# Expert layers of a hybrid block: first product with the features on the partitions, its weights fetched per tile

## The edit

The first product is turned round. The expert's w1 and w3 are the stationary operand, in three blocks of columns, and the transposed rows are the moving one, so the result has the features on the partitions; the transposes of the gated result and the copy after them are gone. Block 0 is the first 128 features of w1, block 1 those of w3, and block 2 holds the last 48 features of both (w1's at 0, w3's at 64, zeros between). The biases are one value per partition and go into the Silu and into VectorE's operation. The stationary operands stand at static addresses: each tile's block of 128 x 372 fp32 (1,488 bytes a row) is fetched by a DMA with a register in its source into a ring of eight. These blocks are laid out once in DRAM by the background loads during the attention, DRAM to DRAM; they take the place of the loads into SBUF, and the biases are written there as single 4-byte elements. The rows' transposes and the result of w2 each have one PSUM bank where they had two. w2 stays in SBUF, its second part moved to partition 64.

```diff
+LOW = 64
+HIDDEN = 2 * P + LOW + FH
+WROW = HIDDEN + 4
...
-    q = keep.w13[:, :, :, :].rearrange("p e i f -> p (e i f)")[:, 0:TILES * (D + LAT)].rearrange("p (t c) -> p t c", c=D + LAT)
-    k = keep.b13[:, :, :, :].rearrange("p e i f -> p (e i f)")[:, 0:TILES * D].rearrange("p (t c) -> p t c", c=D)
+    q = sb("a_q", [P, TILES, D + LAT])
+    k = sb("a_k", [P, TILES, D])
...
-        out += [(keep.w13[:, e, 0, :], dram["w1"][e].rearrange("e d f -> d e f")),
-                (keep.w13[:, e, 1, :], dram["w3"][e].rearrange("e d f -> d e f")),
-                (keep.b13[:, e, 0, :], dram["b1"][e].partition_broadcast(P)),
-                (keep.b13[:, e, 1, :], dram["b3"][e].partition_broadcast(P)),
+        for i, (w, bias, lo) in enumerate((("w1", "b1", 0), ("w3", "b3", LOW))):
+            out += [(w13[e, :, i * P:(i + 1) * P], dram[w][e, :, 0:P]),
+                    (w13[e, :, 2 * P + lo:2 * P + lo + FH], dram[w][e, :, P:F]),
+                    (w13[e, :, HIDDEN + i], dram[bias][e, 0:P]),
+                    (w13[e, lo:lo + FH, HIDDEN + 2 + i], dram[bias][e, P:F])]
...
 # SyncE, per tile
+            if i >= W_RING:
+                sp.wait_ge(s["a"], i - W_RING + 1)
+            e = sp.value_load(keep.expert[0:1, i:i + 1], min_val=0, max_val=E - 1)
+            sp.dma_start(w13[:, i % W_RING, :], keep.w13[bass.ds(e * P, P), :]).then_inc(w_in[i % W_RING], 16)
...
 # TensorE, per tile
-                nc.tensor.matmul(ps[:, 2 + j % 2, 0:2 * F], xsT[:, j % 3, :], w, start=True, stop=True).then_inc(s["h"], 1)
+                w = w13[:, j % W_RING, :]
+                h = ps[:, 2 + 3 * (j % 2):5 + 3 * (j % 2), 0:P]
+                nc.tensor.matmul(h[:, 0, :], w[:, 0:P], xsT[:, j % 2, :], start=True, stop=True)
+                nc.tensor.matmul(h[0:LOW + FH, 2, :], w[:, 2 * P:HIDDEN], xsT[:, j % 2, :], start=True, stop=True)
+                nc.tensor.matmul(h[:, 1, :], w[:, P:2 * P], xsT[:, j % 2, :], start=True, stop=True).then_inc(s["h"], 1)
...
-                for c in range(2):
-                    mm = nc.tensor.transpose(ps[:, 4 + j % 2, c * P:(c + 1) * P], a[:, j % 2, c * P:(c + 1) * P], keep.ident[:, :])
-                mm.then_inc(s["aT_ps"], 1)
...
+                if j >= 1:
+                    pe.wait_ge(s["y"], j)
                 for c in range(2):
+                    mm = nc.tensor.matmul(ps[:, 1, 0:D], aT[:, j % 2, c, :], w2[:, bass.ds(e * (2 * D) + c * D, D)],
+                                          start=(c == 0), stop=(c == 1))
...
 # ScalarE, per tile
-                nc.scalar.activation(act_h[:, j % 2, :], hg[:, j % 2, 0:F], ACT.Silu).then_inc(s["act_h"], 1)
...
-                nc.scalar.copy(aT[:, j % 2, :], ps[:, 4 + j % 2, 0:2 * P]).then_inc(s["aT"], 1)
+                nc.scalar.activation(sil[:, j % 2, 0, :], h[:, 0, :], ACT.Silu, bias=bias[:, 0:1]).then_inc(s["sil"], 1)
+                nc.scalar.activation(sil[LOW:LOW + FH, j % 2, 1, :], h[0:FH, 2, :], ACT.Silu, bias=bias[0:FH, 2:3]).then_inc(s["sil"], 1)
...
 # VectorE, per tile
-                v.tensor_tensor(hg[:, i % 2, :], ps[:, 2 + i % 2, 0:2 * F], bias, ALU.add).then_inc(s["hg"], 1)
...
-                v.tensor_tensor(a[:, j % 2, 0:F], act_h[:, j % 2, :], hg[:, j % 2, F:2 * F], ALU.mult).then_inc(s["a"], 1)
...
+                v.scalar_tensor_tensor(out=aT[:, i % 2, 0, :], in0=h[:, 1, :], scalar=bias[:, 1:2],
+                                       in1=sil[:, i % 2, 0, :], op0=ALU.add, op1=ALU.mult)
+                dve.wait_ge(s["sil"], 2 * i + 2)
+                v.scalar_tensor_tensor(out=aT[low, i % 2, 1, :], in0=h[low, 2, :], scalar=bias[low, 3:4],
+                                       in1=sil[low, i % 2, 1, :], op0=ALU.add, op1=ALU.mult).then_inc(s["a"], 1)
```

More of the change, by code:

```diff
@@ L497, in sb @@
         return ctx.enter_context(nc.sbuf_tensor(name, shape, dt))
-    keep.w13 = sb("w13", [P, E, 2, F])
-    keep.b13 = sb("b13", [P, E, 2, F])
     keep.w2 = sb("w2", [P, E, 2, D])
@@ L517, in background_loads @@
     half = E // 2
-    out = [(keep.gate_w[:, :], dram["gate_w"]),
+    w13 = keep.w13.rearrange("(e d) c -> e d c", d=P)
+    zeros = dram["slot_rows"][0:E * P, 0:LOW - FH + 2]
+    out = [(keep.w13[:, 2 * P + FH:2 * P + LOW], zeros[:, 0:LOW - FH]),
+           (w13[:, FH:P, HIDDEN + 2], zeros.rearrange("(e d) c -> e d c", d=P)[:, FH:P, LOW - FH]),
+           (w13[:, 0:LOW, HIDDEN + 3], zeros.rearrange("(e d) c -> e d c", d=P)[:, 0:LOW, LOW - FH]),
+           (w13[:, LOW + FH:P, HIDDEN + 3], zeros.rearrange("(e d) c -> e d c", d=P)[:, LOW + FH:P, LOW - FH]),
+           (keep.gate_w[:, :], dram["gate_w"]),
            (keep.gate_b[:, :], dram["gate_b"].partition_broadcast(P)),
@@ L531, in background_loads @@
     for e in (slice(0, half), slice(half, E)):
-        out += [(keep.w13[:, e, 0, :], dram["w1"][e].rearrange("e d f -> d e f")),
-                (keep.w13[:, e, 1, :], dram["w3"][e].rearrange("e d f -> d e f")),
-                (keep.b13[:, e, 0, :], dram["b1"][e].partition_broadcast(P)),
-                (keep.b13[:, e, 1, :], dram["b3"][e].partition_broadcast(P)),
+        for i, (w, bias, lo) in enumerate((("w1", "b1", 0), ("w3", "b3", LOW))):
[3 more added lines that the diff above has]
+                    (w13[e, lo:lo + FH, HIDDEN + 2 + i], dram[bias][e, P:F])]
+        out += [
                 (keep.w2[:, e, 0, :], dram["w2"][e, 0:P, :].rearrange("e f d -> f e d")),
-                (keep.w2[0:FH, e, 1, :], dram["w2"][e, P:F, :].rearrange("e f d -> f e d")),
-                (keep.w2[FH:FH + 1, e, 1, :], dram["b2"][e].unsqueeze(0))]
+                (keep.w2[LOW:LOW + FH, e, 1, :], dram["w2"][e, P:F, :].rearrange("e f d -> f e d")),
+                (keep.w2[LOW + FH:LOW + FH + 1, e, 1, :], dram["b2"][e].unsqueeze(0))]
     out += [(slots[IDLE:SLOTS].rearrange("(a b) c -> a (b c)", a=P), dram["slot_rows"][E * P:].rearrange("(a b) c -> a (b c)", a=P))]
@@ L719, in _ @@
                     sp.wait_ge(s["w2_zero"], 1)
-                sp.dma_start(to, src).then_inc(s["loaded"], 16)
+                with nc.allow_non_contiguous_dma(reason="expert biases, one column each"):
+                    sp.dma_start(to, src).then_inc(s["loaded"], 16)
         sp.wait_ge(s["loaded"], 16 * len(loads))
@@ L1372 @@
 XS_RING = 12
+W_RING = 8
 Y_RING = 4
@@ L1382, in experts @@
     xs = sb("xs", [P, XS_RING, ROW])
[L1383 to L1387, removed]
+    w13 = sb("w13", [P, W_RING, WROW])
+    xsT = sb("xsT", [P, 2, P])
+    sil = sb("sil", [P, 2, 2, P])
+    aT = sb("aT", [P, 2, 2, P])
     y = sb("y", [P, Y_RING, D])
@@ L1390, in experts @@
     ps = ctx.enter_context(nc.psum_tensor(tag + "ps", [P, 8, 512], F32))
-    s = semaphores(nc, ctx, tag + "expert", "chain xs0 xs1 xs2 xs3 xs4 xs5 xs6 xs7 xs8 xs9 xs10 xs11 xT_ps xT h hg act_h a aT_ps aT "
-             "y_ps y sent0 sent1 sent2 sent3 back0 back1 back2 back3 summed combined")
+    s = semaphores(nc, ctx, tag + "expert", "xs0 xs1 xs2 xs3 xs4 xs5 xs6 xs7 xs8 xs9 xs10 xs11 ready xT_ps xT h sil a "
+             "w0 w1 w2 w3 w4 w5 w6 w7 y_ps y sent0 sent1 sent2 sent3 back0 back1 back2 back3 summed combined")
+    w_in = [s[f"w{r}"] for r in range(W_RING)]
     xs_in = [s[f"xs{r}"] for r in range(XS_RING)]
@@ L1439, in _ @@
     def _(pe):
-        which = {0: nc.tensor.value_load(keep.expert[0:1, 0:1], min_val=0, max_val=E - 1)}
-        for i in range(N + 5):
+        which = {}
+        w2 = keep.w2[:, :, :, :].rearrange("p e c d -> p (e c d)")
+        pe.wait_ge(s["ready"], 1)
+        for i in range(N + 3):
             if i < N:
                 pe.wait_ge(xs_in[i % XS_RING], 16 * (i // XS_RING + 1))
[L1445 to L1450, removed]
+                if i >= 1:
+                    pe.wait_ge(s["xT"], i)
+                nc.tensor.transpose(ps[:, 0, 0:P], xs[:, i % XS_RING, 0:D], keep.ident[:, :]).then_inc(s["xT_ps"], 1)
+            if 1 <= i <= N:
+                j = i - 1
+                pe.wait_ge(w_in[j % W_RING], 16 * (j // W_RING + 1))
@@ L1451, in _ @@
                 pe.wait_ge(s["xT"], j + 1)
                 if j >= 2:
-                    pe.wait_ge(s["hg"], j - 1)
-                w = keep.w13[:, :, :, :].rearrange("p e i f -> p (e i f)")[:, bass.ds(e * (2 * F), 2 * F)]
-                nc.tensor.matmul(ps[:, 2 + j % 2, 0:2 * F], xsT[:, j % 3, :], w, start=True, stop=True).then_inc(s["h"], 1)
[L1456 to L1459, removed]
+                    pe.wait_ge(s["a"], j - 1)
@@ new lines, in _ @@
+                w = w13[:, j % W_RING, :]
[3 more added lines that the diff above has]
+                nc.tensor.matmul(h[:, 1, :], w[:, P:2 * P], xsT[:, j % 2, :], start=True, stop=True).then_inc(s["h"], 1)
+                which[j] = nc.tensor.value_load(keep.expert[0:1, j:j + 1], min_val=0, max_val=E - 1)
@@ L1460, in _ @@
+            if 3 <= i:
+                j = i - 3
+                e = which.pop(j)
                 pe.wait_ge(s["a"], j + 1)
-                if j >= 2:
-                    pe.wait_ge(s["aT"], j - 1)
```

(46 more changed lines are left out.)

## The program it belongs to

```
logits = xf @ gate_w + gate_b
top_vals, top_idx = top_k(softmax(logits), 2)
h = einsum('td,edh->teh', xf, w1) + b1          # 128 -> 176
g = einsum('td,edh->teh', xf, w3) + b3          # 128 -> 176
a = silu(h) * g
y = einsum('teh,ehd,te->td', a, w2, cw) + cw @ b2   # 176 -> 128
z = silu(xf @ sw1 + sb1) * (xf @ sw3 + sb3) @ sw2 + sb2
x + y + z
```

## The kernel as it stood

| what | value |
|---|---|
| time, median of three | 1292.72 us |
| span of the profiled execution | 1290.7 us |
| time of that execution among the runs | 1291.05 to 1294.33 us |
| expert tiles, first layer: first and last start of the product with w1 and w3 | 793.9 and 915.4 us |
| expert tiles, second layer: the same | 1136.0 and 1257.5 us |
| stretch 870 to 900 us: busy PE, DVE, ACT, POOL | 29.80, 21.91, 14.78, 18.62 us of 30 |
| the same stretch: granted TensorE clock, share of the DMA engines, rate | 1.00, 0.32, 88 GB/s |
| stretch 1180 to 1210 us: busy PE, DVE, ACT, POOL | 29.93, 22.19, 14.85, 18.66 us of 30 |

### Its profile

One profiled execution on the slowest core, in us unless ns is written; L12 is line 12 of the kernel. 1 busy time (PEld: TensorE's weight loads), 2 busy tenths in 40 slices (PEclk: granted clock), 3 DMA queues, 4 the chain that ended last, 5 costly groups with the idle time before them and its releaser, 6 DMA issues. The chain is left out here.

```text
span 1290.7 us, 23507 instructions
## 1 busy us (share of the span) xinstructions
PE 1062.6 (82%) x6680; PEld 585.1 (45%) x6680; DVE 891.7 (69%) x2533; ACT 619.4 (48%) x1301; POOL 451.6 (35%) x556
## 2 busy tenths in 40 slices
PE   4766589999999999999868984999457599489991
PEld 3444234444444444444255652666333466356660
DVE  4899588888888888888065672777463666457772
ACT  5654126666666666666726521554240265135540
POOL 1155211122222222111202773666510057636664
PEclk9677569999999999999987996999875699889996
DMA  2013323222343233220000131333400011223326
GB/s 79 13 62 101 88 51 73 41 61 62 63 87 60 49 69 66 61 61 18 11 3 15 54 84 51 88 88 87 148 20 0 1 36 53 78 69 87 90 78 207
DMA packets 85222, 81.05 MB, mean 63 GB/s; under 512 B 15093, under 2 KB 70694, under 8 KB 85066
## 3 DMA queue, kind: packets, MB, share of 16 engines
q1 hardware_dynamic: 75626, 60.00, 19.4%
q0 software_dynamic: 9216, 19.02, 4.6%
q10 hardware_dynamic: 256, 0.53, 0.2%
HBM read 51.65 MB, written 30.59 MB: 64 GB/s over the span
## 5 line engine op out<-in xcount | busy, mean ns | idle before, releaser
L896 DVE TENSOR_REDUCE b_mx<-b_ps_sm 128x1 f32<-128x512 f32 (+3 forms) x768 | 379.7, 550 | 64.2 <-PE b_ps_sm L812 36.3
L775 ACT ACTIVATE b_probs<-b_ps_sm 128x1024 f32<-128x1024 f32 (+3 forms) x384 | 290.8, 808 | 196.6 <-PE b_ps_sm L850 195.9
L828 PE MATMUL b_ps_o<-b_probs,v 128*9 128x512 f32 (+3 forms) x1536 | 161.4, 493 | 0.5 <-POOL b_probs L756 0.3
L756 POOL TENSOR_SCALAR_AFFINE_SELECT b_probs<-b_probs 128x512 f32<-128x512 f32 x128 | 81.5, 636 | 202.4 <-ACT b_probs L775 202.4
L808 PE MATMUL b_ps_sm<-b_k_stack,b_q_stack 72*128 72x512 bf16 (+1 forms) x480 | 143.9, 340 | 1.2
L812 PE MATMUL b_ps_sm<-b_maskneg,b_ident_b 128*128 128x128 bf16 x512 | 114.7, 229 | 0.0
L850 PE MATMUL b_ps_sm<-b_q_stack,b_k_stack 75*128 75x512 bf16 (+1 forms) x480 | 110.6, 327 | 0.0
L1141 POOL DMA_INDIRECT slots<-f2rows,f2slot x64 | 63.3, 989 | 120.4 <-ACT f2rows L1225 101.2
L1432 POOL DMA_INDIRECT parted<-f1e_y,f1e_xs x80 | 76.6, 958 | 63.7 <-DVE f1e_y L1529 62.8
L1432 POOL DMA_INDIRECT parted<-f2e_y,f2e_xs x80 | 76.7, 958 | 63.5 <-DVE f2e_y L1529 62.6
L808 PE MATMUL b_ps_sm<-k_stack,q_stack 72*128 72x512 bf16 (+3 forms) x288 | 89.7, 361 | 10.8 <-POOL b_maskneg L730 9.8
(11 more groups left out here) (310 smaller groups left out, 2014.9 us busy)
## 6 DMA issues: line engine op xcount, KB each, us to landing
b_k_stack<-k_parts SPq DMA_DIRECT2D x30, 192.0 KB
b_q_stack<-q_parts SPq DMA_DIRECT2D x90, 64.0 KB
f1e_xs<-slots SPq DMA_DIRECT2D x80, 65.0 KB, 1.9
f2e_xs<-slots SPq DMA_DIRECT2D x80, 65.0 KB, 1.8
f1e_back<-parted SPq DMA_DIRECT2D x4, 1024.0 KB, 9.1
f2e_back<-parted SPq DMA_DIRECT2D x4, 1024.0 KB, 9.1
k_stack<-k_parts SPq DMA_DIRECT2D x18, 192.0 KB
q_stack<-q_parts SPq DMA_DIRECT2D x54, 64.0 KB
```

Source lines behind the costliest of these rows:

```text
L756: nc.gpsimd.affine_select(out=blk, in_=blk, compare_op=ALU.is_ge, fill=0.0, base=0, pattern=[[0, G], [1, P]], channel_multiplier=-1).then_ ...
L775: nc.scalar.activation(probs[:, i % 3, 2 * hp:2 * hp + 2, 0:w], ps_s[:, hp, :, 0:w], ACT.Exp, scale=SCALE).then_inc(s["exp"], 1)
L828: mm = nc.tensor.matmul(ps_o[32 * j:32 * j + HD + 1, lo - hf * HALFQ:HALFQ], keep.v[:, b * NT + kb, g * G + j, :], probs[:, i % 3, j, 0:w] ...
L896: nc.vector.tensor_reduce(mx[:, u % 2, c // HALFQ, j * NT + qt:j * NT + qt + 1], ps_sm[:, bank_of[at], 0:keys], AX_X, ALU.max).then_inc(s[ ...
```

## Forecast, written ahead of the run

TensorE was taken to bound the expert tiles before; after, 1.42 us a tile was likeliest, between TensorE's sum and a VectorE loop. 1292.7 - 13 (tiles) + 3 (4-byte elements) - 2 (shallower pipeline) = 1281 us, range 1258 to 1306.

## On the chip

Run time went up by 9.7%.

The kernel takes 1417.66 us (median of 4, 1415.28 to 1423.37) where it took 1292.76: 1.0969 times as long, 95% interval 1.0945 to 1.0994, some 125 us more. The profiled execution spans 1413.6 us against 1290.7.

What follows compares the result with a forecast made beforehand.

Steps and rivals of the forecast that it cites:

- TensorE's sum: TensorE's work per expert tile: 0.11 row transpose, at most 0.78 first product and 0.52 w2 product, 1.41 us, 0.09 less.
- the forecast's 1.42: Likeliest time per expert tile in us, taken between TensorE's sum and the w2 bank's loop; 160 tiles give 13 us.
- The loop through the one bank of the w2 result: Expert tiles: product, Silu, gates, scaling, signals, w2 product and transpose take about 3.0 us for two tiles, 1.45 to 1.5 each.
- The weights' traffic: Expert tiles: weights add 0.8 us of all DMA engines to 0.5 before, 1.3 us a tile, just inside 1.42.
- 4-byte elements in the attention: Biases written as single elements during the attention, some thousands beside 75,626 packets, add up to 3 us.
- the shallower pipeline: Its effect on the whole kernel: it gives back 2 us.
- The strongest way to the other side: Weight traffic or the VectorE loop sets 1.6 us a tile, 16 us more, 1308 us; slower overall had chance 0.23.

## Review

### Why the prediction was wrong

The main cause of the 125 us is SyncE's added work, not the new products. SyncE had issued one fetch per tile, that of the rows, with one register load; this took it about 1.14 us where nothing held it. Fetching the weights per tile gave it a second load and a second fetch, and its turn became 2.20 us where TensorE had needed 1.50 for a tile. With that addition alone, put into the kernel before, the time was 1415.5 us (one run) against 1417.7 after the whole change. Behind it the change built a second limit of nearly the same size, a loop of 2.17 us between TensorE and VectorE. With the register load of the expert left out (every tile then gets the first expert's w1, w3 and biases) the kernel took 1395.9 us, with a third buffer for the gated result 1415.9, with both 1313.6 (one run).

Point by point:

- *TensorE's sum: one transpose, six records of 0.13 at most and the w2 product, 1.41 us in place of 1.50, or near 1.2 at 0.11 a record.* The direction was right and the saving was underrated: the three matmuls took 0.66 us, and where nothing held TensorE up (register load left out, third buffer, two banks for the w2 result) its turn was 1.25 us. This is the term that the forecast of a faster kernel rested on, and it was never the limit.
- *SyncE's work was not in the prediction at all; of the fetches only the bytes were counted.* This is the step that failed. A register load with its checks costs 0.57 us of SyncE's time and an issue with the steps around it 0.53 (0.33 without them), so the addition is 1.10 us a tile and the turn 2.20, not the forecast's 1.42. The Trainium skill, "DMA: Bandwidth & Descriptors", section "Latency and other measured facts", has a floor of about 600 ns for a `tensor_load`. Here the load itself was 0.27 us, below that figure; only the whole up to the next instruction, 0.57, comes near it.
- *The loop through the one bank of the w2 result: about 3.0 us for two tiles, 1.45 to 1.5 each.* The w2 result has one PSUM bank, and VectorE scales it only after both gate operations of a later tile. This loop exists, and at 3.28 us, once the other two limits were out of the way; two banks took 15 us off (1313.6 to 1298.8). By its own sum the forecast should have taken this 1.45 to 1.5, the longer of its two limits, and not 1.42. The estimate missed mainly a hand-over: the scaling ended at 861.00 (860.65 and 0.35) and the w2 product that waited for it started at 861.25, so 0.25 us where all hand-overs together had been given 0.15. The smaller part is the operations: the Silu was put at 0.33 and each gate at 0.33, though the Silu of before took 0.35; they took 0.37 and 0.35 to 0.36. But it was not the tightest loop. The gate operation of a tile overwrites the buffer of the tile two before it, so it waits for that tile's w2 product; that one waits for the scaling of the tile before, which VectorE does after the gates of the last turn. Gate 0.35, gate 0.36, scaling 0.35, w2 product 0.71 and the hand-overs between them close on a single tile: 2.17 us. The prediction looked at the bank alone and not at the two buffers together with it. A third buffer opens this loop, as the runs show; from the order of the waits a second bank would too, but no run has the bank alone.
- *The weights' traffic: 1.3 us of all DMA engines per tile, just inside the pace, with a prefetch of eight.* The amount was right: 0.55 of the time at 2.27 us a tile is 1.25 us. It didn't matter: with nearly all of the weights' bytes taken away and the instructions kept, the kernel took 1415.3 us. In 840 to 900 us the run without the register load and with the third buffer had the DMA engines busy 0.76 of the time at 1.64 us a tile, and no wait for a transfer ended last.
- *Up to 3 us for the 4-byte elements in the attention, 2 us back from the shallower pipeline.* Neither shows, and together they come to under 1 us. The first rows were transposed at 791.99 us against 792.91, and in the run without the register load and with the third buffer the span outside the two stretches of tiles was 1052.2 us, against 1051.7 before.
- *The strongest way to the other side: the traffic or the VectorE loop sets 1.6 us a tile, 1308 us.* A loop of VectorE was one of the two limits, but with 2.17 us instead of 1.6; the traffic was none.

What stays open: SyncE's turn is not always 2.20 us. In the first expert stage after the change the 80 fetches of weights start 2.29 us apart on average (first at 789.20, last at 970.37 us), with a median of 2.21; 13 of the 79 turns took 2.33 to 3.62. That is where the pace of 2.27 comes from. Some of these turns hold an issue of the rows' fetch of up to 1.45 us instead of 0.33. Such issues also appear in the kernel before with the extra fetch (1.66) and with nearly all of the weights' bytes taken away (up to 1.31). What lengthens the turns was not found. Nor was any run made with SyncE's work moved to another engine and the real expert fetched, so how near to TensorE's 1.25 us the stage could come is not shown.

### What to carry to other kernels

Price an added fetch twice: in bytes for the DMA engines and in instructions for the engine that issues it, register loads included, and compare the second with the pace of a tile. Here one fetch with its load took about 1.14 us before the change, so two could not fit into 1.50; and an engine's busy share doesn't count issuing, so an issuing engine can be the next limit unseen. The Trainium skill, "DMA: Bandwidth & Descriptors", section "Rules for kernel authors", says that issuing from several engines doesn't add bandwidth but saves sequencer time; here no run shows it, but sequencer time is what was short. For each buffer that a pipeline reuses, go round the loop from its overwriting back to itself, in the engines' real order of steps, and divide by the number of tiles it spans; and where two edits give 2 and 22 us alone and 104 together, look for limits one behind the other before dropping either.

### What the runs showed of the hardware

The register load took 0.26 to 0.27 us on SyncE, but the steps that follow before the next instruction doubled it to 0.57. In stretches where the granted clock was 1.00, three fp32 matmuls that move 128 columns, each with its own weights (128, 112 and 128 columns), followed each other every 0.22 us, so turning a 352-column product round (0.62 us) into three of them (0.66 us) was nearly free, although six sets of weights were loaded instead of two.
